# Two attention layers on one core: the middle stage, the second attention and the last stage written as one interleaved block

### Which function is being tuned?

```python
def L0(x, c, mask):                      # x (32,56,256), c (32,1500,256)
    q = (layer_norm(x, ln1_w, ln1_b) @ q_w + q_b); k = c @ k_w + k_b; v = c @ v_w + v_b     # 16 heads of 16
    o = softmax(where(mask, q @ k.T * scale, -max)) @ v
    hidden = o @ cproj_w + cproj_b + x
    y = gelu(layer_norm(hidden, ln2_w, ln2_b) @ fc_w + fc_b, approximate=True)              # 256 -> 1024
    return hidden + y @ proj_w + proj_b
def L1(x, c, mask):                      # 32 query heads, 8 key heads, of 8
    q = x @ Wq + bq; k = c @ Wk + bk; v = c @ Wv + bv
    o = softmax(q @ k.T * scale + mask) @ v
    h = o @ Wo + bo + x
    return (h - mean(h)) * rsqrt(var(h) + eps) * gamma + beta
out = L1(L0(x, ctx, mask0), ctx, mask1)
```

### Which lines change?

`middle`, `attention1` and `last` become one function, `fused1`. The middle and last work is cut into 16 pairs of batches (112 tokens) in place of four chunks of 448, and each pair into steps; each step has a fixed place among the 32 groups of a pair of batches of the attention (`MID`, `LAST`). While the attention works on pair p, the middle steps of pair p + 2 and the last steps of pair p - 1 run. The middle steps of pairs 0 and 1 come ahead of the first unit (`MID_FIRST`), in 32 groups that hold no attention but for the maxima of the first unit. All these steps, and the key and value projections, share one PSUM bank, `pj`; before TensorE writes to it again, it waits for the engine that reads it. Division, row statistics, the splitting of the queries and two steps of gelu stay on VectorE; column biases and the squares and tanh of gelu go to ScalarE; residual biases go to GpSimd. The square root becomes an integer guess with three refining steps on VectorE, and the gelu function becomes tanh with its argument computed. The o sums and the hidden rows stay in SBUF; only the queries and the result go to DRAM. GpSimd's subtractions for the mask and the keys are cut into thirds. The order of exp tiles and PV within a group is as before.

```diff
-def attention1(nc, q_stack, ctx_t, amask, wk, bk, wv, ones_d, eye_d, i2_d, ident_d, o_t):
+def fused1(nc, d):
...
+    KV_AT = ({0: 0, 3: 1, 7: 2}, {1: 0, 3: 1, 5: 2})
+    T_AT = ({11: 0, 12: 1, 14: 2}, {6: 0, 7: 1, 10: 2})
+    MID = {"sums": 1, "o_t": 4, "cproj": 9, "y_t": 13, "fc0": 18, "fc1": 20, "proj": 25, "x_t": 28, "q": 30}
+    MID_FIRST = {"sums": 1, "o_t": 2, "cproj": 3, "y_t": 6, "fc0": 7, "fc1": 8, "proj": 12, "x_t": 13, "q": 14}
+    LAST = {"sums": 5, "o_t": 8, "oproj": 15}
...
+        ot_pair = two("ot_pair", [128, 2 * UB, S])
...
+        def middles(p, stage, at):
+            if p < 0:
+                return tuple(m for m in range(2) if MID_FIRST[stage] + 15 * m == at)
+            return (p + 2,) if MID[stage] == at and p + 2 < PAIRS else ()
+
+        def lasts(p, stage, at):
+            return (p - 1,) if p >= 1 and LAST[stage] == at else ()
+
+        def slots():
+            for b in range(-2, B):
+                for k in range(16):
+                    yield b, 4 * b + k // 4, k % 4, b // 2, 16 * (b % 2) + k
+
...
+            def store_queries(p):
+                x = p % 2
+                sp.wait_ge(s_qs, p + 1)
+                for m in range(2):
+                    for r in range(6):
+                        sp.dma_start(q_rows[m, :, r, :, p * S:(p + 1) * S],
+                                     q_parts[x][:, Q_PART[r], m, :]).then_inc(s_qst[x], 16)
...
+                    if u == 0 and b % 2 == 0 and p >= 0 and p + 1 < PAIRS:
+                        store_queries(p + 1)
+                    if u == 0 and batch_in(b + 3) and b + 3 >= 2:
+                        wait(sp, s_kd, NCH * (b + 2))
+                        load_ctx(b + 3, (b + 3) % 2)
+                    if b == -2 and u == 3:
+                        store_queries(0)
...
+            def bias_residual(p):
+                pool.wait_ge(s_hid, p + 1)
+                wait(pool, s_x1, p)
+                nc.gpsimd.tensor_tensor(hid_b[0:S], hid[0:S], bp[0:S], ALU.add).then_inc(s_hb, 1)
...
+            for b in range(-2, B):
+                p = b // 2
+                if b % 2 == 0 and p >= 1:
+                    bias_out(p - 1)
+                if batch_in(b + 1):
+                    split_mask(b + 1)
+                if b % 2 == 0 and p >= 0 and p + 2 < PAIRS:
+                    bias_x(p + 2)
+                if b % 2 == 1 and p >= 1:
+                    scale_y(p - 1)
+                if batch_in(b + 2):
+                    split_keys(b + 2)
+                if b % 2 == 0:
+                    for m in ((0, 1) if p < 0 else (p + 2,)):
+                        if m < PAIRS:
+                            bias_residual(m)
+            bias_out(PAIRS - 1)
...
+            for b, w, ss, p, at in slots():
+                if ss == 1 and unit_in(w) and unit_in(w - 1):
+                    drain_o(w - 1)
+                if unit_in(w):
+                    for j in range(3):
+                        exp_tile(w, 3 * ss + j)
+                k = at % 16
+                if k in KV_AT[b % 2] and batch_in(b + 2):
+                    copy_kv(b + 2, KV_AT[b % 2][k])
...
+                for h in range(2):
+                    for m in middles(p, f"fc{h}", at):
+                        bias_fc(m, h)
+                    for m in middles(p, f"fc{h}", at - 1):
+                        square_fc(m, h)
+                    for m in middles(p, f"fc{h}", at - 3):
+                        tanh(m, h)
...
+            def inverse_root(ag, rs, eps):
+                step(nc.vector.tensor_scalar(scaled[0:S], ag[0:S, 1:2], eps, ROOT_SCALE, ALU.add, ALU.mult))
+                dve.wait_ge(s_dv, steps[0])
+                step(nc.vector.tensor_scalar(rs[0:S].bitcast(I32), scaled[0:S].bitcast(I32), 1, None,
+                                             ALU.logical_shift_right))
+                dve.wait_ge(s_dv, steps[0])
+                step(nc.vector.tensor_scalar(rs[0:S].bitcast(I32), rs[0:S].bitcast(I32), -1, ROOT_GUESS, ALU.mult,
+                                             ALU.add))
+                dve.wait_ge(s_dv, steps[0])
+                for three in (3.0, 12.0, 768.0):
+                    step(nc.vector.tensor_scalar(square[0:S], rs[0:S], rs[0:S, 0:1], scaled[0:S, 0:1], ALU.mult, ALU.mult))
+                    dve.wait_ge(s_dv, steps[0])
+                    step(nc.vector.tensor_scalar(rs[0:S], square[0:S], -three, rs[0:S, 0:1], ALU.add, ALU.mult))
+                    dve.wait_ge(s_dv, steps[0])
...
+            def gelu_argument(p, h):
+                x, g = fx[h], act_t[:, 4 * h:4 * h + 4, :]
+                dve.wait_ge(s_fsq, 2 * p + h + 1)
+                nc.vector.scalar_tensor_tensor(out=g, in0=g, scalar=GELU_A, in1=x[:], op0=ALU.add,
+                                               op1=ALU.mult).then_inc(s_fw, 1)
...
+            for b, w, ss, p, at in slots():
+                t = 4 * w + ss + LEAD
+                if unit_in(t // NSS):
+                    reduce_part(t // NSS, t % NSS)
+                    if t % NSS == 3:
+                        split_max(t // NSS)
+                for m in middles(p, "sums", at - 1):
+                    dve.wait_ge(s_sum, m + 1)
+                    divide(o_n, inv, L0.heads, L0.hd, s_on)
+                for m in middles(p, "cproj", at - 1):
+                    hidden(m)
+                for m in middles(p, "cproj", at - 2):
+                    inverse_root(aggr, rstd, L0.eps)
...
+            bank = [None]
+
+            def bank_free():
+                if bank[0]:
+                    pe.wait_ge(*bank[0])
+
+            def read_by(signal, n):
+                bank[0] = (signal, n)
...
+            def project_columns(src, weight, first, count):
+                for j in range(count):
+                    for kt in range(KT):
+                        mm = nc.tensor.matmul(pj[:, j * S:(j + 1) * S], weight[:, kt, (first + j) * 128:(first + j + 1) * 128],
+                                              src[:, kt, :], start=(kt == 0), stop=(kt == KT - 1))
+                return mm
+
+            def middle_sums(p):
+                bank_free()
+                pe.wait_ge(s_in[p % 2], 32 * (p // 2 + 1))
+                pe.wait_ge(s_mid_w, 16 * len(mid_weights))
+                gather_sums(ot0[p % 2], gather0, 4).then_inc(s_sum, 1)
+                read_by(s_on, p + 1)
...
+            def middle_fc(p, h):
+                bank_free()
+                pe.wait_ge(s_yt, 2 * p + 2)
+                project_columns(y_t, wf, 4 * h, 4).then_inc(s_fc, 1)
+                read_by(s_fx, 4 * (2 * p + h + 1))
...
+            for b, w, ss, p, at in slots():
+                t = 4 * w + ss + LEAD
+                if unit_in(t // NSS):
+                    max_scores(t // NSS, t % NSS)
+                if unit_in(w):
+                    for j in range(3):
+                        exp_scores(w, 3 * ss + j)
+                k = at % 16
+                if k in KV_AT[b % 2] and batch_in(b + 2):
+                    project_kv(b + 2, KV_AT[b % 2][k])
+                if k in T_AT[b % 2] and batch_in(b + 1):
+                    transpose_values(b + 1, T_AT[b % 2][k])
+                for m in middles(p, "sums", at):
+                    middle_sums(m)
+                for m in middles(p, "o_t", at):
+                    middle_o_t(m)
...
+                if ss == 3 and unit_in(w + 1):
+                    transpose_max(w + 1)
+                for j in range(3):
+                    if ss > 0 and unit_in(w):
+                        use_probs(w, 3 * ss - 3 + j)
+                    if ss == 0 and unit_in(w - 1):
+                        use_probs(w - 1, SLOTS - 3 + j)
...
+            last_sums(PAIRS - 1)
+            last_o_t(PAIRS - 1)
+            last_oproj(PAIRS - 1)
...
-    middle(nc, a["x"], o_t0, a[w0 + "v_b"], a[w0 + "cproj_w"], a[w0 + "cproj_b"], a[w0 + "ln2_w"], a[w0 + "ln2_b"], a[w0 + "fc_w"],
...
-    attention1(nc, q1, a["ctx_t"], a["amask"], a[w1 + "Wk"], a[w1 + "bk"], a[w1 + "Wv"], a["ones"], a["eye1"], a["i2"], a["ident"], o_t1)
-    last(nc, hidden, o_t1, a["bv_heads1"], a[w1 + "Wo"], a[w1 + "bo"], a[w1 + "gamma"], a[w1 + "beta"], a["ident"], a["gather1"], out)
+    fused1(nc, {"q_stack": q1, "o_t0": o_t0, "out": out, "ctx_t": a["ctx_t"], "amask": a["amask"], "x": a["x"],
...
```

More of the change, by code:

```diff
@@ L1134, in sb, with two @@
             return ctx.enter_context(nc.sbuf_tensor("a1_" + name, shape, dt))
+        def two(name, shape, dt=F32):
+            return [sb(f"{name}{i}", shape, dt) for i in range(2)]
         def pb(name, shape):
@@ L1233, in _ @@
                 sp.dma_start(dst, src).then_inc(s_weights, 16)
+            for p in range(2):
+                load_middle(p)
+            load_mask(0, 0)
             for s in range(4):
@@ L1241, in _ @@
             sp.wait_ge(s_init, MEMSETS)
[L1242 to L1258, removed]
+            sp.wait_ge(s_rows, 16 * 24)
+            for b in range(-2, B):
+                p = b // 2
+                for u in range(UB):
```

(190 more changed lines are left out.)

788 lines of the change are left out of this document (299 added, 489 removed).

### Where does the old version spend its time?

How to read it: one execution, slowest core, us unless ns; L and a number is a source line. 1 busy time by engine, 2 the same in 40 slices (tenths; PEclk the granted TensorE clock), 3 DMA queues, 4 the chain that set the end, 5 groups by cost and what they waited for, 6 DMA issues and landing times. The chain is left out here.

```text
span 3352.6 us, 103743 instructions
## 1 busy us (share of the span) xinstructions
PE 3086.1 (92%) x43360; PEld 1879.2 (56%) x43360; DVE 1948.4 (58%) x4928; ACT 1467.7 (44%) x3254; POOL 1402.6 (42%) x1106
## 2 busy tenths in 40 slices
PE   2899999999999999969739999999999999999977
PEld 1466666666665666646515555555555555555556
DVE  5344444444444444533327777777777777777845
ACT  0133333333333333421116666666666666666640
POOL 0555545555554455400053544455444544345400
PEclk7999999999999999968869999999999999999985
DMA  5777777767777777531043443444434444334332
GB/s 131 163 170 162 162 161 161 162 162 162 162 162 162 162 162 162 120 105 44 23 125 111 117 117 101 115 110 116 116 98 112 116 117 116 98 110 118 81 91 77
DMA packets 319947, 420.68 MB, mean 125 GB/s; under 512 B 187276, under 2 KB 222732, under 8 KB 319480
## 3 DMA queue, kind: packets, MB, share of 16 engines
q1 hardware_dynamic: 259984, 396.81, 47.5%
q10 hardware_dynamic: 59496, 17.24, 2.6%
HBM read 159.35 MB, written 25.69 MB: 55 GB/s over the span
## 5 line engine op out<-in xcount | busy, mean ns | idle before, releaser
L1412 DVE CUSTOM_DVE_ANT_0 a_mx<-a_mx,a_mask_f 128x500 f32<-128x500 f32 x1536 | 1002.6, 708 | 361.2 <-PE a_mx L1435 361.2
L1353 ACT ACTIVATE a_probs<-a_ex 128x448 f32<-128x448 f32 x1536 | 725.1, 545 | 455.9 <-PE a_ex L1452 455.8
L987 DVE TENSOR_REDUCE a_neg_max<-a_mx 128x1 f32<-128x1500 f32 x256 | 440.5, 1721 | 510.3 <-PE a_mx L1012 510.3
L1452 PE MATMUL a_ex<-a_stack_q,a_stack_k 112*128 112x224 bf16 (+1 forms) x3072 | 551.4, 260 | 0.0
L1449 PE MATMUL a_ex<-a_i,a_stack_m 120*128 120x448 bf16 x1536 | 548.0, 357 | 3.7 <-ACT a_stack_q L1362 0.5
L935 ACT ACTIVATE a_probs<-a_ex 128x448 f32<-128x448 f32 x768 | 363.2, 549 | 399.4 <-PE a_ex L1024 399.3
L1078 PE MATMUL a_pj<-a_ctxt,a_w_sb 128*128 128x512 f32 (+1 forms) x768 | 375.9, 612 | 44.8 <-DVE a_identb L956 38.1
L1474 PE MATMUL a_pv<-a_probs,a_v_sb 128*9 128x112 f32 x12288 | 400.0, 260 | 0.0
L1272 POOL TENSOR_SCALAR a_mask_f<-a_mask_f 128x1500 f32<-128x1500 f32 x32 | 127.5, 3986 | 636.2 <-DMA a_mask_f<-in_amask 612.7
L1064 PE MATMUL a_pj<-a_w_sb,a_ctxt 128*128 128x256 f32 (+1 forms) x1536 | 388.6, 396 | 4.4 <-ACT a_v_sb L919 2.7
L1452 PEld LDWEIGHTS a_ex<-a_stack_q,a_stack_k 112*128 112x128 bf16 (+1 forms) x3072 | 302.1, 98 | 144.5 <-issue 1.3
(11 more groups left out here) (139 smaller groups left out, 3460.5 us busy)
## 6 DMA issues: line engine op xcount, KB each, us to landing
a_stack_k<-a_k_parts SPq DMA_DIRECT2D x384, 375.0 KB
a_ctxt<-in_ctx_t SPq DMA_DIRECT2D x64, 1500.0 KB, 6.6
a_stack_k<-a_mask_p SPq DMA_DIRECT2D x256, 164.1 KB
a_stack_k<-a_k_parts SPq DMA_DIRECT2D x1536, 23.4 KB
a_mask_f<-in_amask SPq DMA_DIRECT2D x64, 328.1 KB
o_t<-a_ot_sb ACTq DMA_DIRECT2D x192, 56.0 KB, 3.8
l_ot<-o_t SPq DMA_DIRECT2D x4, 1792.0 KB, 9.4
a_kmask<-in_kmask SPq DMA_DIRECT2D x32, 187.5 KB, 7.5
```

Of the source, the lines that this page charges most:

```text
L987: nc.vector.tensor_reduce(neg_max[w % 2][:, pair:pair + 1], mx[:, :, 0:CH], AX.XY, ALU.max, negate=True).then_inc(s_mxd, 1)
L1353: nc.scalar.activation(probs[(3 * ss + j) % NP][:], ex[j][:, 0:COLS], ACT.Exp).then_inc(s_exp, 1)
L1412: nc.vector.tensor_tensor_reduce(out=mx[j][:, 0:CH], in0=mx[j][:, 0:CH], in1=mask_f[x][:, c * CH:(c + 1) * CH], scale=1.0, scalar=-3.40282 ...
L1452: mm = nc.tensor.matmul(bank[:, g * 4 * LQ:(g + 1) * 4 * LQ], stack_k[s][0:ROWS_EXP[g], g, keys], stack_q[s][0:ROWS_EXP[g], 4 * g:4 * g + ...
```

### What were the times without the change?

| | |
|---|---|
| median of 3 runs | 3346.68 us (3346.5 to 3351.52) |
| profiled execution | 3354.36 us, span 3352.6 us |
| TensorE busy | 3086.1 us, 92% of the span |
| VectorE busy | 1948.4 us, 58% |
| ScalarE busy | 1467.7 us, 44% |
| GpSimd busy | 1402.6 us, 42% |
| mean granted TensorE clock | 0.951 |

### Faster or slower?

The edit saved 1.1% of the run time.

The changed kernel takes 3308.15 us (median, 3305.76 to 3311.22) beside 3346.59 us before: a ratio of 0.9888, with a 95% interval of 0.9867 to 0.9908. It is about 38 us faster, a small gain but clear of the noise. The forecast was 3305 us.

What follows compares the result with a forecast made beforehand. TensorE was taken to bound attention1's units, chains of dependent steps and loads the middle, attention1's start and last. Saving 276 us, returning 196 and adding 40 of waits gives 3347 - 80 + 40, about 3305 us, range 3240 to 3370.

Steps and rivals of the forecast that it cites:

- Serial stages that go: Between the attentions 313 us shrink to about 130, at the end 113 us to about 20; together this saves 276 us.
- TensorE work that comes into the units: Of 173 us middle work 151 us, and of 48 us last work 45 us, fall among attention1's units: 196 us return.
- Pricing a cut matmul by an existing record of the same width: MLP's first projection, cut from 448 to 112 columns: 512 records at 119 ns each, thus 61 us.
- Waits of TensorE on the other engines among the units: Single bank and in-order engines cost 0.25 us for each of 11 steps in 15 rounds, about 40 us.
- The sum: Whole kernel: 3347 us, less 80 us left of the saving, plus 40 us of waits, about 3305 us.
- The strongest rival: In the units VectorE, at 76%, falls behind; TensorE waits 0.9 us a step, 150 us: about 3417 us; chance of slower 0.17.

### Why the prediction came out right, and what it missed

The forecast was a sum of terms, and each came out close. In part that is luck, as errors inside the terms cancel.

- Serial stages that go: 276 us were forecast, from 313 us between the attentions to an estimated 130, and from 113 us at the end to 20. Measured: from 313.8 to 138.6 us and from 115.6 to 14.6 us, 276 us. One stage gave 8 us less than forecast and the other 8 us more.
- TensorE work that comes into the units: forecast 196 us. Measured: its busy time there grew by 199 us. Pricing a cut matmul by an existing record of the same width held: 119 ns a record from the old transposes of 112 columns, 122 ns in the new projection. That the total is so near is in part chance: by their own groups the moved matmuls take 208 us, and the maximum tiles, whose number is as before, take 16 us more (316.7 us in place of 300.5); overlap with neighbours takes 25 us off again.
- Waits of TensorE on the other engines among the units: forecast 40 us. Measured: idle time went from 4 to 41 us, 37 us more.
- The sum: 3305 us forecast, 3308.15 us measured, from 3346.59 us.

**The main cause of the outcome.** The change takes 276 us of serial stages away and pays 236 us among the units, which TensorE already filled (1480 of 1484 us). Of the 236 us, 199 are busy time of TensorE and 37 are idle time. With VectorE's gelu steps cut to a quarter and its square roots left unrefined, TensorE's busy time there was 183 us above the one before; by that estimate some 183 us are the moved work itself and some 53 us come from waiting, which also keeps the maximum tiles from overlapping. So most of the gain is lost again because the moved work had little idle time to hide in.

What the sum did not tell is which half gains. The middle stage had TensorE busy for 182 of its 246 us, so most of what interleaving saves there returns as TensorE work: with the middle stage alone interleaved the stretch ahead of the units got 186 us shorter and the units 203 us longer (162 us of it TensorE's busy time), and the kernel took 3367.13 us, 23 us more than before. The last stage had 74 us busy in 113, at a clock of 0.58, and among the units, at full clock, its groups take 46 us: with it alone interleaved the kernel took 3321.71 us, 22 us less. Together they gain 38 us, since the units grow by 40 us less than the two growths alone add up to. Some 17 of these are TensorE's busy time: the maximum tiles, which VectorE reduces late, grew by 16 or 17 us with either half alone and by 16 us with both. The other 24 are idle time; of these, 9.9 us of waits behind 14 square roots of the last stage became 0.7 us, since half of a projection now stands there.

**The step that failed is the nature of the waits.** The forecast spread them evenly, 0.25 us at each of 11 steps of a pair (the change has 12). In the trace 36 us lie in three places: 14.2 us where the transposes of the values meet the shared PSUM bank before VectorE has added the MLP's result (about 1 us in each of 14 pairs), 13.5 us before maximum tiles that VectorE reduces late, 10.1 of them right behind its square roots, and 8.3 us before exp tiles. That the total agreed with the allowance is chance. Nor are work and waits independent terms: with the moved projections and transposes cut to one matmul a step, 114 us less by their groups, the units got only 75 us shorter; idle time took 16 us of the rest, and the maximum tiles' group grew by another 12. With VectorE's gelu steps cut to a quarter and the root's refinement left out the kernel took 3281.24 us, 27 us less than the full change, though TensorE's work was the same.

**The strongest rival was nearer than it looked.** The forecast held out that VectorE might fall behind with small dependent operations, make TensorE wait 0.9 us at each step, and put the kernel at 3417 us. The waits behind the square roots, chains of nine such operations, came to no more than 10.1 us. VectorE can fall behind in another way, of which the forecast did not speak: on its gelu steps. What holds that down is a part of the change, GpSimd's subtractions cut into thirds. With these put back into one piece the kernel took 3368.06 us, 60 us more than the full change and 23 us more than the kernel before on the same chip. VectorE's gelu operations, with two operands in SBUF, last up to 3.5 us there, in place of 1.8, because they wait until GpSimd's running instruction ends; TensorE then waits 1.8 us for VectorE's maxima once in a pair and soon after runs at half clock for some microseconds. So the sign of the result hangs on a piece size on an engine that is busy for less than half of the time. The Trainium skill (SBUF — State Buffer, "Who interferes with whom") states that a VectorE instruction with two SBUF inputs contends with a GpSimd instruction that reads SBUF, and that the port pair they share is an exclusive lock; the trace agrees, with gelu steps that last 620 ns at best and, where one lasts longer in that kernel, an end about 0.5 us after that of the GpSimd instruction that ran at its start.

### What carries over to other kernels?

Work that moves into a stage which TensorE fills pays about its full TensorE time, and waits come on top (208 us of moved groups, 236 us more among the units). A serial stage is thus worth interleaving as far as its TensorE is idle or slow, and each stage is to be judged by itself; in this kernel the one with 74 of 113 us busy at a clock of 0.58 paid, and the one with 182 of 246 us at 0.78 did not. Price the moved matmuls by records of their new width. Then look at the in-order engines on which TensorE comes to wait, and cut the long GpSimd instructions that VectorE can meet into pieces; thirds were worth 60 us here, and no other size was tried.

### What was not expected of the hardware?

- With VectorE's gelu steps cut to a quarter, an operation of 128x112 elements on two SBUF operands still took 860 ns on average, from 260 ns up to 1433 ns, where the full one of 448 columns takes 620 ns undisturbed: most of its length here was waiting.
- In the changed kernel the same normalization of 112x256 took 409 to 411 ns in the middle steps and 410 to 3101 ns in the last ones. The 12 that lasted longer than 411 ns all started while GpSimd's 3.99 us instruction on the mask ran, which the change leaves whole, and ended 0.14 or 0.15 us after it.
- With GpSimd's subtractions in one piece, a wait of 1.82 us in a stage that is otherwise full, and two of 0.26 and 0.25 us behind it, were followed by a fall of the granted clock to half in each of the 14 pairs with middle steps. The Trainium skill (TensorE: Matmul & The Clock Gate, "What's actually happening") says that the gate follows how busy the array has been lately; in one such place TensorE was busy for 1.03 and 0.76 us in the two windows of 2 us before the one in which the clock fell, which fits.
- Yet like waits did not always bring a fall. At the last square root among the units TensorE waited 1.62, 0.26 and 0.26 us in the changed kernel, and the clock fell to half, its only fall there after the first microseconds. With the last stage alone interleaved it waited 1.62, 0.25 and 0.25 us at the same place, and the clock stayed at full speed, though TensorE was busy for 0.77 us of the 2 us up to the end of the third wait in both. What else decided it stays open.
